# A macaron transformer block: wide maxima, block transposes, and value products moved inside the step

**Profile.** One profiled execution on the slowest core, in us unless ns is written; L12 is line 12 of the kernel. 1 busy time (PEld: TensorE's weight loads), 2 busy tenths in 40 slices (PEclk: granted clock), 3 DMA queues, 4 the chain that ended last, 5 costly groups with the idle time before them and its releaser, 6 DMA issues.

```text
span 1003.8 us, 18161 instructions
## 1 busy us (share of the span) xinstructions
PE 938.7 (94%) x5212; PEld 415.8 (41%) x5212; DVE 781.9 (78%) x1476; ACT 652.4 (65%) x1347; POOL 153.1 (15%) x496
## 2 busy tenths in 40 slices
PE   7999999999999999999999999999999999998998
PEld 5566644333333333333333333333333333332565
DVE  4787786588888888898888888888888885530475
ACT  3566404477777777777777777777777765456442
POOL 6333310011111111111111111111111110111130
PEclk9999955599999999999999999999999995566999
DMA  3233310000000000000000000000000000000011
GB/s 93 75 105 104 106 32 23 23 23 23 23 23 24 24 25 28 30 25 22 22 22 22 22 23 29 31 26 22 22 22 22 22 24 1 2 1 1 22 31 33
DMA packets 24596, 31.36 MB, mean 31 GB/s; under 512 B 2800, under 2 KB 17392, under 8 KB 24560
## 3 DMA queue, kind: packets, MB, share of 16 engines
q1 hardware_dynamic: 23872, 30.32, 9.6%
q10 hardware_dynamic: 688, 0.59, 0.2%
HBM read 21.73 MB, written 8.39 MB: 30 GB/s over the span
## 4 chain that ended last, share of the span: by engine, by line
PE 79%; ACT 15%; issue 3%; DVE 2%; DMA 0%; POOL 0%; ACTq 0%; DVEq 0%
PE bank L948 28%; PE bank L936 25%; ACT probs L600 14%; PE bank L903 5%; PE bank L842 4%; PE bank L853 4%; PE bank L843 4%; PE bank L968 2%; DVE mx L741 1%; PE bank L878 1%; PE bank L867 1%; PE bank L831 1%; PE bank L868 1%; PE bank L870 1%; PE bank L957 1%
## 5 line engine op out<-in xcount | busy, mean ns | idle before, releaser
L741 DVE TENSOR_REDUCE mx<-bank 128x1 f32<-128x512 f32 x1024 | 636.2, 684 | 112.2 <-PE bank L903 108.3
L600 ACT ACTIVATE probs<-bank 128x512 f32<-128x512 f32 x1024 | 535.7, 603 | 204.2 <-PE bank L936 204.1
L936 PE MATMUL bank<-q_op,k_op 36*128 36x512 f32 x1024 | 400.8, 478 | 49.4 <-ACT probs L600 46.9
L903 PE MATMUL bank<-k_op,q_op 33*128 33x512 f32 x1024 | 405.6, 485 | 2.8 <-DVE mx L741 2.7
L936 PEld LDWEIGHTS bank<-q_op,k_op 36*128 36x128 f32 x1024 | 182.3, 199 | 360.5 <-ACT probs L600 290.8
L948 PE MATMUL bank<-probs,v 128*32 128x512 f32 x2048 | 299.4, 660 | 0.0
L903 PEld LDWEIGHTS bank<-k_op,q_op 33*128 33x128 f32 x1024 | 182.2, 199 | 14.7 <-DVE mx L741 9.6
L656 DVE SCALAR_TENSOR_TENSOR gated<-th,bank 128x512 f32<-128x512 f32 x48 | 32.7, 680 | 68.8 <-ACT th L531 68.5
L948 PEld LDWEIGHTS bank<-probs,v 128*32 128x32 f32 x2048 | 41.7, 111 | 69.1 <-ACT probs L600 67.7
L531 ACT ACTIVATE th<-bank 128x512 f32<-128x512 f32 x48 | 28.6, 595 | 44.8 <-PE bank L843 44.7
L438 POOL TENSOR_TENSOR r_mix<-r_sum,omw 128x16 f32<-128x16 f32 x32 | 7.1, 221 | 317.8 <-DVE r_sum L771 317.8
(11 more groups left out here) (85 smaller groups left out, 460.2 us busy)
## 6 DMA issues: line engine op xcount, KB each, us to landing
q_op<-q_spill SPq DMA_DIRECT2D x64, 128.0 KB
k_op<-k_spill SPq DMA_DIRECT2D x128, 64.0 KB
q_spill<-q_p SPq DMA_DIRECT2D x8, 512.0 KB, 3.7
x_n<-x SPq DMA_DIRECT2D x8, 256.0 KB, 3.0
x_r<-x SPq DMA_DIRECT2D x8, 256.0 KB, 3.3
k_spill<-k_p SPq DMA_DIRECT2D x8, 256.0 KB, 3.9
out<-out_c SPq DMA_DIRECT2D x8, 256.0 KB, 2.3
q_op<-m_rows SPq DMA_DIRECT2D x64, 12.0 KB
```

What stands on the lines that cost most here:

```text
L600: act.activation(probs[:, i % 2, 2 * g + half, :], t_b[(4 * i + q) % 3][:, :], ACT.Exp, scale=SM_SCALE).then_inc(p_ready, 1)
L741: dve.tensor_reduce(mx[:, par, g, st, half:half + 1], a_b[n % 3][:, :], AX.X, ALU.max).then_inc(a_used, 1)
L903: mm(a_b[idx % 3][:, :], q_op[rows, slot, P * st:P * st + P], k_op[rows, slot, 512 * half:512 * half + 512], start=True, stop=True).then_i ...
L936: mm(t_b[idx % 3][:, :], k_op[rows, u, P * i:P * i + P], q_op[rows, u, 512 * half:512 * half + 512], start=True, stop=True).then_inc(t_rea ...
```

**Old kernel.**

- time, median of 3 runs: 1010.07 us (1007.08 to 1010.46)
- the profiled execution's own time: 1005.64 us
- its span: 1003.8 us
- PE busy: 938.7 us (94%)
- DVE busy: 781.9 us (78%)
- ACT busy: 652.4 us (65%)
- POOL busy: 153.1 us (15%)
- chain that ended last: PE 79%, ACT 15%, issue 3%, DVE 2%
- mean granted TensorE clock: 0.917

**Task.**

```python
x = x + 0.5 * ffn(layernorm(x))                      # silu(x wg) * (x wu), then wd; hidden 384
q, k, v = xn @ Wq, xn @ Wk, xn @ Wv                  # xn = layernorm(x)
probs = softmax(einsum('bsnd,btnd->bnst', q4, k4) / sqrt(8))
a_dot = einsum('bnst,btnd->bsnd', probs, v4)
a_mem = (elu(q) @ memory) / (elu(q) @ memory_norm)
x = x + a_dot * (1 - w) + a_mem * w                  # w = sigmoid(memory_weight)
x = x + 0.5 * ffn(layernorm(x))
```

**Patch.** The row maximum is taken over both halves at once, from a tile of two banks, and negated there; VectorE transposes the split maxima and the sums in blocks of 32 x 32, in place of TensorE's transposes with their evictions by ScalarE. The split maxima then go to the operand in eight transfers per pair in place of two. The order of the four score products is by query head, and the value products stand between the two heads. Layer-norm statistics of phase 3 that are taken in the last iteration are spread over several steps, and the dummy products ahead of the loop are larger.

```diff
-MPARTS = 3
+MPARTS = 4
+MUSED = 3
+SQ = 32
+BLOCKS = P // SQ
+MLOADS = GROUP * BLOCKS
...
+        wide = [ctx.enter_context(nc.psum_tensor(f"wide{n}", [P, 1024], f32)) for n in range(2)]
...
-            return q % GROUP, q // GROUP
+            return GROUP - 1 - q // 2, q % 2
 
         def other_quarter(q):
 
-            return GROUP - 1 - q % GROUP, q // GROUP
+            return q // 2, q % 2
...
-            def m_to_operand(K, slot, par):
-
-                sp.wait_ge(m_sb, at(1, K, 1))
+            def m_to_operand(K, slot):
+
+                sp.wait_ge(m_turned, at(1, K, 1))
                 for g in range(GROUP):
-                    sp.dma_start(q_op[HALF * g + MAXROW:HALF * g + MAXROW + MPARTS, slot, :].bitcast(f32)
-                                 .rearrange("a (t p) -> a t p", p=P),
-                                 m_rows[MPARTS * TILES * g:MPARTS * TILES * (g + 1), par, :]).then_inc(m_in, 16)
+                    rows = q_op[HALF * g + MAXROW:HALF * g + MAXROW + MPARTS, slot, :].bitcast(f32).rearrange(
+                        "a (t b i) -> a t b i", b=BLOCKS, i=SQ)
+                    for b in range(BLOCKS):
+                        sp.dma_start(rows[:, :, b, :], m_rows[SQ * b:SQ * b + SQ, g, :]).then_inc(m_in, 16)
...
+            def row_maxima(K, par, st, heads=range(GROUP)):
+
+                for g in heads:
+                    dve.wait_ge(a_ready, at(2 * TILES, K, 2 * st + g + 1))
+                    dve.tensor_reduce(m_neg[:, par, g, st:st + 1], wide[g][:, :], AX.X, ALU.max, negate=True
                                       ).then_inc(a_used, 1)
...
+            def turn_max(K):
+
+                dve.wait_ge(m_split, at(MSTEPS, K, MSTEPS))
+                if not (isinstance(K, int) and K == 0):
+                    dve.wait_ge(m_in, at(16 * MLOADS, K, 0))
+                dve.transpose(m_rows[:, :, :].rearrange("p g i -> p (g i)"),
+                              m_parts[:, :, :, :].rearrange("p g a t -> p (g a t)")).then_inc(m_turned, 1)
+
+            def turn_sums(J, par):
+
+                dve.wait_ge(pv_done, at(1, J, 1))
+                if not (isinstance(J, int) and J < 2):
+                    dve.wait_ge(xm_added, at(1, J, -1))
+                dve.transpose(o_s[:, par, :, :, :].rearrange("p g t e -> p (g t e)"), pv_b[:, :]).then_inc(o_sb, 1)
...
+                        maxima = not (last and u + n >= SLOTS)
+                        if maxima:
+                            row_maxima(J + n, (u + n) % 2, st, [0])
+                        if i == 1 and not (first and u == 0):
+                            turn_sums(J - 1, (u - 1) % 2)
+                        if i == 2 and not (first and u == 0):
                             reciprocals(J - 1, (u - 1) % 2)
+                        if i == 6 and not (last and u == SLOTS - 1):
+                            turn_max(J + 1)
+                        if maxima:
+                            row_maxima(J + n, (u + n) % 2, st, [1])
...
                 if idx == 0:
-                    pe.wait_ge(m_in, at(16 * GROUP, J, 16 * GROUP))
+                    pe.wait_ge(m_in, at(16 * MLOADS, J, 16 * MLOADS))
...
-                for q in range(2 * GROUP):
-                    m = mm(pv_b[VPAD * q:VPAD * q + VPAD, :], v9[:, par, i, :], probs[:, i % 2, q, :],
+                for b in range(BLOCKS):
+                    m = mm(pv_b[VPAD * b:VPAD * b + VPAD, :], v9[:, par, i, :], probs[:, i % 2, :, :, SQ * b:SQ * b + SQ],
                            start=(i == 0), stop=(i == TILES - 1))
...
-                        if i == 2 and not (first and u == 0):
-                            transpose_sums(J - 1, (u - 1) % 2)
-                        if i == 6 and not (last and u == SLOTS - 1):
-                            transpose_max(J + 1, (u + 1) % 2)
                         for q in range(2 * GROUP):
+                            if q == GROUP and i > 0:
+                                weigh_values(J, u % 2, i - 1)
+                            elif q == GROUP and not (first and u == 0):
+                                weigh_values(J - 1, (u - 1) % 2, TILES - 1)
                             scores(J, u, i, q)
                             if not (last and u + n >= SLOTS):
                                 max_scores(it, u, J, n, st, q)
-                        if i > 0:
-                            weigh_values(J, u % 2, i - 1)
-                        elif not (first and u == 0):
-                            weigh_values(J - 1, (u - 1) % 2, TILES - 1)
```

More of the change, by code:

```diff
@@ L47 @@
 MCOLS = GROUP * MPARTS * TILES
+MSTEPS = 6
+SQ = 32
+BLOCKS = P // SQ
+MLOADS = GROUP * BLOCKS
 def build(nc, x, wq, wk, wv, memory, memory_norm, memory_weight, wg_t, wu_t, wd_t, out):
@@ L111, in build @@
         k_op = sb("k_op", [P, SLOTS, S], f32r)
[L112 to L117, removed]
-        v9 = sb("v9", [P, 2, TILES, VPAD])
[L119 to L126, removed]
+        m_neg = sb("m_neg", [P, 2, GROUP, TILES])
+        m_hi, m_mid = sb("m_hi", [P, GROUP, TILES], bf16), sb("m_mid", [P, GROUP, TILES], bf16)
+        m_res = sb("m_res", [P, GROUP, TILES])
+        m_parts = sb("m_parts", [P, GROUP, MPARTS, TILES])
+        m_rows = sb("m_rows", [P, GROUP, SQ])
+        probs = sb("probs", [P, 2, GROUP, TILES, P])
+        v9 = sb("v9", [P, 2, TILES, VPAD])
+        o_s = sb("o_s", [P, 2, GROUP, TILES, SQ])
+        r_sum = sb("r_sum", [P, 2, GROUP, TILES])
+        r_mix = sb("r_mix", [P, GROUP, TILES])
+        omw_16 = sb("omw_16", [P, GROUP, TILES])
+        o_n = sb("o_n", [P, GROUP, TILES, DH])
+        warm = sb("warm", [P, 512], bf16)
+        wide = [ctx.enter_context(nc.psum_tensor(f"wide{n}", [P, 1024], f32)) for n in range(2)]
+        banks = [wide[n // 2][:, 512 * (n % 2):512 * (n % 2) + 512] for n in range(4)]
+        banks += [bank(f"bank{n}") for n in range(4, 8)]
         gate_b, up_b = (banks[0], banks[2]), (banks[1], banks[3])
         tr_b, y_b, q_b, k_b = banks[4], banks[5], banks[6], banks[7]
-        a_b, t_b, pv_b, misc_b = banks[0:3], banks[3:6], banks[6], banks[7]
+        t_b, pv_b = banks[4:7], banks[7]
         xn_in, xr_in = [sem("xn_in0"), sem("xn_in1")], [sem("xr_in0"), sem("xr_in1")]
@@ L154, in build @@
         loaded = [sem(f"loaded{s}") for s in range(SLOTS)]
[L155 to L159, removed]
+        a_ready, a_used, m_split, m_turned, m_in = (
+            sem(n) for n in ("a_ready", "a_used", "m_split", "m_turned", "m_in"))
+        t_ready, p_ready, pv_done = (sem(n) for n in ("t_ready", "p_ready", "pv_done"))
+        v9_ready, o_sb, o_rec, o_norm, xm_added = (
+            sem(n) for n in ("v9_ready", "o_sb", "o_rec", "o_norm", "xm_added"))
         stored = [sem("stored0"), sem("stored1")]
@@ L309, in _ @@
             spill(CHUNKS // 2 - 1, 1)
-            def m_to_operand(K, slot, par):
-                sp.wait_ge(m_sb, at(1, K, 1))
+            def m_to_operand(K, slot):
+                sp.wait_ge(m_turned, at(1, K, 1))
                 for g in range(GROUP):
-                    sp.dma_start(q_op[HALF * g + MAXROW:HALF * g + MAXROW + MPARTS, slot, :].bitcast(f32)
-                                 .rearrange("a (t p) -> a t p", p=P),
-                                 m_rows[MPARTS * TILES * g:MPARTS * TILES * (g + 1), par, :]).then_inc(m_in, 16)
-            m_to_operand(0, 0, 0)
+                    rows = q_op[HALF * g + MAXROW:HALF * g + MAXROW + MPARTS, slot, :].bitcast(f32).rearrange(
+                        "a (t b i) -> a t b i", b=BLOCKS, i=SQ)
+                    for b in range(BLOCKS):
+                        sp.dma_start(rows[:, :, b, :], m_rows[SQ * b:SQ * b + SQ, g, :]).then_inc(m_in, 16)
+            m_to_operand(0, 0)
             for h in range(2):
@@ L330, in pairs @@
                     if not (last and u == SLOTS - 1):
-                        m_to_operand(J + 1, (u + 1) % SLOTS, (u + 1) % 2)
+                        m_to_operand(J + 1, (u + 1) % SLOTS)
             attention_loop(sp, pairs)
@@ L359, in _ @@
             pool.memset(neg_one[:, :], -1.0)
+            pool.memset(warm[:, :], 1.0)
             pool.memset(mem_s[:, :], 0.0)
@@ L409, in _ @@
             pool.memset(v9[:, :, :, :], 0.0)
+            pool.memset(m_parts[:, :, MUSED, :], 0.0)
             phase1(CHUNKS // 2, 0)
@@ L413, in split_max @@
             def split_max(K, par):
[L415 to L426, removed]
+                wait_alone(pool, a_used, at(2 * TILES, K, 2 * TILES))
+                if not (isinstance(K, int) and K == 0):
+                    wait_alone(pool, m_turned, at(1, K, 0))
+                pool.tensor_copy(m_hi[:, :, :], m_neg[:, par, :, :]).then_inc(m_split, 1)
+                wait_alone(pool, m_split, at(MSTEPS, K, 1))
+                pool.tensor_tensor(m_res[:, :, :], m_neg[:, par, :, :], m_hi[:, :, :], ALU.subtract).then_inc(m_split, 1)
+                pool.tensor_copy(m_parts[:, :, 0, :], m_hi[:, :, :]).then_inc(m_split, 1)
+                wait_alone(pool, m_split, at(MSTEPS, K, 3))
```

(137 more changed lines are left out.)

**After the run.** Change in run time: +37.8%.

The kernel after takes 1390.95 us (median of 4 runs, 1389.93 to 1391.43) against 1009.54 us before in the same comparison: the ratio is 1.3782, 95% interval 1.3755 to 1.3808. The forecast was 1,380 us.

What follows compares the result with a forecast made beforehand. It took the attention loop as the bound: eight slowed steps of 33.6 us plus a 2.8 us wait make 36.4 a pair, 13.7 more, over 27 pairs 370 us; forecast 1,380 us, between 1,085 and 1,420.

Steps and rivals of the forecast that it cites:

- Eight transfers on one queue make TensorE wait: Attention loop, each pair: eight transfers of maxima at 0.80 us, 6.4 us of issue, leave TensorE waiting about 5 us.
- The 1.9 us for the last to land: Transfers of the maxima to the score operand: after the eight issues, the last needs about 1.9 us to land.
- The wait at the half clock, 2.8 us a pair: Attention loop: the wait for the transfers, begun in longer steps, is 2.8 us per pair.
- A gap in each pair brings the half clock: Attention loop: after a gap in each pair, eight slow steps and the wait make 36.4 us a pair, 13.7 more.
- Steps of 4.20 us, and 1.9 us saved per pair at the full clock: Attention loop: eight slowed steps take 33.6 us; otherwise steps of about 2.6 us make 20.8, saving 1.9 per pair.

Runs made afterwards that it cites:

- the run with both edits: Kernel after plus 24 dummy products ahead of the loop, maxima taken five steps ahead, sums turned before the maximum of step 1; 1337.2 us.
- the last two experiments: Kernel after with maxima five steps ahead and sums turned in step 0 between its maxima: with a dummy-product burst ahead of the loop 964.39 us, without 1310.44 us.

**Why the prediction was right.**

The forecast was 1,380 us, and 1390.95 was measured, against 1009.54 before.

**Main cause.** The attention loop runs at half TensorE's clock (0.50 granted from 158 to 1,310 us), and this costs 11.27 of the 13.44 us by which a pair became longer. The loop is entered at that level, as in the kernel before; nothing that is left in it raised the clock, there or in the run without the two waits (0.50 from 200 to 1,200 us); and where it rose, it fell again at one of the two new waits: at that for the transfers with the burst (3.79 us) and with the four transposes (3.90 to 4.01 us), at that for the sums in the run with both edits (1.12 us). This is shown by leaving out one of these at a time: with a burst of dummy products ahead of the loop and both waits removed the kernel takes 964.39 us, with a clock of 1.00 from 200 to 800 us; without the burst 1310.44 us at 0.50; with the burst and both waits left 1388.44 us, at 0.50 from the first wait on (192 to 1,200 us).

That the loop lost what raised its clock when it lost the four 128 x 128 transposes per pair is likely, and shown only in part. The kernel before went from 0.50 to 1.00 right behind its first four, near 198 us, but not behind those at 841 and 876 us. Put back as dummies with both waits left, they were followed by a rise in 3 of 32 pairs, where the loop of the kernel after, without them, showed none (0.50 from 158 to 1,310 us). No run put them back with the waits removed.

**The sum by pairs.** From 22.70 us before to 36.14 after is 13.44 per pair. Without the two waits and at the full clock a pair of the new order takes 21.76, so the new order saves 0.94. The same loop at the half clock takes 33.03: the clock costs 11.27. The two waits, at the half clock, add the last 3.11. Over the 27 pairs that the kernel before ran at the full clock that is 363 of the 381 us that were lost.

**Eight transfers on one queue make TensorE wait.** Right. They were priced at 0.80 us each and took 0.68 (5.42 us for eight). The 1.9 us for the last to land was the author's estimate, for which the forecast showed no row. In the trace of before, the load for the next pair's first score product waits for these transfers and starts 2.08 us after their issues end (510.74 minus 508.66, rows 1); in the run with the burst ahead of the loop the last was awaited 1.12 us.

```profile
510.74 0.18 PEld L936 LDWEIGHTS bank<-q_op,k_op 36*128 36x128 f32 x1 [0.84 <-DMA q_op<-m_rows]
```

At the full clock the wait was put at about 5 us and measured 3.79 in a pair that ran there thanks to a burst of dummy products ahead of the loop; at the half clock it is 1.12, in the pair near 663 us.

**The wait at the half clock, 2.8 us a pair.** The size was right (3.11 measured) and the make-up was not, so the size is luck. The prediction saw only the transfers, which at the half clock cost 1.12 us. A second wait, for VectorE to turn the sums, is the larger one: 2.14 us, because the turn is queued behind a wide maximum of 1.22 us that itself waits for TensorE.

**A gap in each pair brings the half clock.** This is the step that was only half right. The reading behind the forecast is in rows 2 and 3: behind a gap of 0.68 us, at 822.53, the value bursts of the kernel before at 826.58 and 830.78 took 1.93 us, and from 826 to 830 us the granted clock was 0.50 with TensorE busy for all of the 4.00 us. The forecast took it that a gap in each pair would do the same to a clock that starts high. In the kernel after it never rose between 158 and 1,310 us, so no gap had anything to lower; the gaps would have sufficed, as the run with the burst and both waits showed (1388.44 us), but taking them away alone left the clock at 0.50 and the time at 1310.44 us. Either way the loop runs at 0.50, so the forecast time did not suffer; that part is luck too. The reading that would have found it stood in the trace of before: 0.50 at the loop's entry, and the transposes just ahead of the rise.

In this case busy time by itself did not raise the clock: the loop without the waits and without the burst was busy for 198.45 of 200.00 us (600 to 800) and stayed at 0.50.

**Steps of 4.20 us, and 1.9 us saved per pair at the full clock.** The 4.20 us are the distance between the value bursts at 826.58 and 830.78 in rows 2, and eight of them the 33.6 us of the forecast. A step of the kernel after at the half clock measured 4.07 us. At the full clock it was put at 2.6 us and measured 2.67 (512.88 minus 510.21, in the run with the four transposes), and the change of pairs still costs some time, 21.76 us against 8 x 2.67 = 21.4; so 0.94 us was saved where 1.9 was forecast. Neither term moves the outcome.

**What to carry to other kernels.**

Read the granted clock beside the busy share before anything else: here TensorE was 99% busy at a granted clock of 0.50 (198.45 of 200.00 us, 33.03 us a pair) and 93% busy at 1.00 (186.91 of 200.00 us, 21.76 us a pair). What raised the clock in a tuned kernel may be work that looks like overhead (here the rise to 1.00 at 200 us stood right behind four transposes of 1.12 us), so look at what stands just before each rise before removing it. When one transfer becomes several on one queue, or a drain is moved to another engine's queue, find the first product that has to wait for it; here the two waits, worth 3.11 us per pair, were enough to lose the clock that a burst had raised (0.50 from 192 us on), worth 11.27. If a first remedy fails, look in its trace for the wait that is left, before giving up the mechanism.

**What the runs showed of the hardware that was not expected.**

Dummy bf16 products of 128 x 512, two after each thin score product, left the clock at 0.50 in the kernel after (150 to 160 us, 10.00 of 10.00 us busy); 24 more of them in one piece ahead of the loop, in the run with the burst, were followed by 1.00 (165 to 185 us). Behind four transposes of 128 x 128 it rose in 3 pairs of 32 in the run that put them back, and in the kernel before near 198 us but not behind those at 841.08 and 875.95.

Behind a wait of 1.12 us, in the run with the burst and with the wait for the sums halved, the clock fell to 0.50 and stayed there up to 1,200 us, while in the run with the burst and without the two waits it stayed at 1.00 from 200 to 840 us, past waits of up to 0.45 us at the changes of pairs (as at 506.15 us). The length of one wait does not tell the whole: in the last pair of the kernel before, where no products for the maxima are left, waits of 0.45 to 0.55 us stood in each of the first four steps (903.48 to 911.97 us), and the clock fell from 1.00 (908 to 912 us) to 0.57 (912 to 916) and 0.50 (916 to 920).

How long the kernel before stays at the half clock changes from run to run. Of its seven runs beside the last two experiments the fastest, 987.05 us, had a mean granted clock of 0.943 and the slowest, 1014.67 us, one of 0.906. If all of their time is put at one of the two levels, 0.50 and 1.00, that the windows of before show at 190 to 198 and at 200 to 204 us, that is about 112 and 190 us at 0.50, and at 22.70 us a pair against 33.6 (eight steps of 4.20) the difference costs about 25 of the 28 us between the two; this is an estimate from these clocks and steps.
